# Six more input buffers for the shared expert's last halves, and an earlier split of the second expert weights, in a decoder layer with routed experts

## The edit

Six buffers `xs3_late` hold the inputs of halves 10 to 15. SyncE loads them behind the loads of tiles 24 to 29, and the six `half_load` calls of the tail go. The split of the second expert weights `w2` into high and low parts is done in one piece of four steps, where two steps stood; the other two had come later, on VectorE behind the tile table. The low part of half 4's hidden values moves ahead of the table on VectorE.

```diff
+LATE = 2 * EARLY + 4
+        xs3_late = sb("xs3_late", [P, HALVES - LATE, KD, HB])
+        def half_input(n):
+
+            return xs3[:, n % 2] if n < LATE else xs3_late[:, n - LATE]
...
+            def late_load(i):
+                if i == 0:
+                    sp.wait_ge(xpv_done, 2 * B)
+                b, h = divmod(LATE + i, 2)
+                sp.dma_start(xs3_late[:, i], x_turned[b, :, :, h * HB:(h + 1) * HB]
+                             ).then_inc(xs3_late_in, 16)
...
                 if n in (2 * META, 2 * META + 1):
                     half_load(2 * EARLY + 2 + n - 2 * META)
+                if 3 * META <= n < 3 * META + HALVES - LATE:
+                    late_load(n - 3 * META)
...
             for b in range(3):
                 results_load(b)
-            half_load(10)
             for b in range(3, 5):
                 results_load(b)
-            half_load(11)
             for b in range(5, B):
                 results_load(b)
-            half_load(12)
             half_out(0)
             half_out(1)
-            half_load(13)
             half_out(2)
             half_out(3)
-            half_load(14)
             half_out(4)
             half_out(5)
-            half_load(15)
...
             def shared_hi(n):
                 b, h = divmod(n, 2)
-                act.wait_ge(xs3_in[h], 16 * (b + 1))
+                if n < LATE:
+                    act.wait_ge(xs3_in[h], 16 * (b + 1))
+                else:
+                    act.wait_ge(xs3_late_in, 16 * (HALVES - LATE))
...
-                               xs3[:, h].rearrange("p k s -> p (k s)"), ACT.Copy
+                               half_input(n).rearrange("p k s -> p (k s)"), ACT.Copy
...
             shared_hi(4)
-            weights_hi(1, 0)
-            weights_hi(1, 1)
+            for i in range(4):
+                weights_hi(1, i)
             row_norm(B - 1, 1)
...
             router_exp(B - 1)
-            weights_hi(1, 2)
-            weights_hi(1, 3)
...
             shared_lo(4)
-            weights_lo(1, 0)
-            weights_lo(1, 1)
+            for i in range(4):
+                weights_lo(1, i)
...
             dve.tensor_copy(zero_i[:], next_row[0:1, :]).then_inc(zero_done, 1)
+            shared_hidden_lo(4)
...
-            weights_lo(1, 2)
-            weights_lo(1, 3)
             shared_add(3)
-            shared_hidden_lo(4)
             shared_hidden_lo(5)
```

More of the change, by code:

```diff
@@ L241, in decoder_layer @@
         l2_done = sem("l2_done"); yt_done = sem("yt_done")
-        xs3_in = [sem(f"xs3_in{i}") for i in range(2)]
+        xs3_in = [sem(f"xs3_in{i}") for i in range(2)]; xs3_late_in = sem("xs3_late_in")
         xsh_done = sem("xsh_done"); xsl_done = sem("xsl_done")
@@ L1714, in shared_lo @@
                 dve.tensor_tensor(xs2[1][:, h].rearrange("p k s -> p (k s)"),
-                                  xs3[:, h].rearrange("p k s -> p (k s)"),
+                                  half_input(n).rearrange("p k s -> p (k s)"),
                                   xs2[0][:, h].rearrange("p k s -> p (k s)").bitcast(F32),
```

## The program it belongs to

```python
x = x + self_attention(layernorm(x))            # 16 heads of 16
x = x + softmax(layernorm(x) @ ctx.T / 16) @ ctx   # 64 context rows in each batch
h = layernorm(x)                                # 4096 tokens of 256
logits = h @ w_router.T                         # 8 experts
weight, expert = top_k(softmax(logits), 2); weight /= sum(weight)
moe = sum over the two of weight * (square(relu(h @ w1[expert].T)) @ w2[expert].T)
shared = square(relu(h @ ws1.T)) @ ws2.T        # hidden size 512
out = x + shared + moe
```

## Where the time went without the edit

| What | Value |
| --- | --- |
| Median of 3 runs | 947.94 us (944.91 to 949.83) |
| Profiled execution | 944.41 us, span 942.6 us |
| TensorE busy (PE) | 854.0 us, 91% |
| VectorE busy (DVE) | 657.2 us, 70% |
| ScalarE busy (ACT) | 591.8 us, 63% |
| Mean granted clock of TensorE | 0.966 |
| Loads of half inputs (xs<-x_turned) | 16 of 256 KB, 5.9 us to landing (median) |

### Its profile

The page is one execution under the profiler, slowest core; times in us unless marked ns, Lnnn a source line. Parts: engine busy times, 40 slices in busy tenths (PEclk is TensorE's granted clock), DMA queues, the critical chain, the costliest instruction groups (busy, mean ns, idle before and its releaser), DMA issues. The chain is left out here.

```text
span 942.6 us, 17677 instructions
## 1 busy us (share of the span) xinstructions
PE 854.0 (91%) x5232; PEld 514.9 (55%) x5232; DVE 657.2 (70%) x1551; ACT 591.8 (63%) x1259; POOL 320.9 (34%) x325
## 2 busy tenths in 40 slices
PE   4599999989999999999999999989966999999887
PEld 2223324435444443533543444436965999999887
DVE  4678687687878878777777787784673566664445
ACT  3236676666666667666666756887552677776544
POOL 1103211220264155126326303316365445554310
PEclk9679999999999999999999999999987899999989
DMA  3724942123135133314514513205322555453992
GB/s 115 175 53 119 206 108 69 51 85 75 48 119 97 37 96 104 78 51 131 89 42 133 121 47 133 77 13 147 128 80 68 152 155 140 142 142 109 262 249 92
DMA packets 103938, 102.15 MB, mean 108 GB/s; under 512 B 26646, under 2 KB 97558, under 8 KB 103574
## 3 DMA queue, kind: packets, MB, share of 16 engines
q1 hardware_dynamic: 91046, 78.93, 32.7%
q0 software_dynamic: 12800, 22.10, 8.4%
HBM read 59.68 MB, written 41.24 MB: 107 GB/s over the span
## 5 line engine op out<-in xcount | busy, mean ns | idle before, releaser
L1411 DVE TENSOR_REDUCE mneg<-bank 128x1 f32<-128x512 f32 x512 | 335.5, 682 | 110.3 <-PE bank L619 108.0
L1124 ACT ACTIVATE probs<-bank 128x512 f32<-128x512 f32 x512 | 284.1, 602 | 192.9 <-PE bank L674 191.3
L619 PE MATMUL bank<-KS,QS 96*128 96x512 bf16 x512 | 201.9, 396 | 25.8 <-DVE mneg L1411 15.4
L674 PE MATMUL bank<-QS,KS 98*128 98x512 bf16 x512 | 195.4, 384 | 2.0 <-ACT probs L1124 1.7
L687 PE MATMUL bank<-probs,VO 128*32 128x512 f32 x1024 | 136.4, 604 | 7.2 <-ACT o_sb L1070 6.7
L674 PEld LDWEIGHTS bank<-QS,KS 98*128 98x128 bf16 x512 | 50.5, 99 | 137.9 <-ACT probs L1124 74.6
L619 PEld LDWEIGHTS bank<-KS,QS 96*128 96x128 bf16 x512 | 50.1, 98 | 116.4 <-DVE mneg L1411 80.0
L2029 POOL DMA_INDIRECT y_rows<-yt,mt x72 | 69.0, 958 | 76.8 <-ACT yt L1307 76.5
L1962 POOL DMA_INDIRECT x_rows<-xn,rows_i x64 | 66.2, 1034 | 46.8 <-DVE rows_i L1619 28.7
L851 PE MATMUL bank<-ws,hs 128*128 128x256 f32 x384 | 56.4, 309 | 18.2 <-DVE hs L1724 16.9
L851 PE MATMUL bank<-w,xT 128*128 x432 | 71.7, 303 | 0.2 <-DVE xT L1865 0.2
(11 more groups left out here) (128 smaller groups left out, 1265.2 us busy)
## 6 DMA issues: line engine op xcount, KB each, us to landing
qk_parts<-parts SPq DMA_DIRECT2D x32, 384.0 KB, 2.5
QS<-qk_parts SPq DMA_DIRECT2D x192, 64.0 KB, 3.1
KS<-qk_parts SPq DMA_DIRECT2D x192, 64.0 KB, 3.2
xt<-x_rows SPq DMA_DIRECT2D x72, 128.0 KB, 2.1
xs<-in_x SPq DMA_DIRECT2D x8, 512.0 KB, 6.4
x_turned<-xrT SPq DMA_DIRECT2D x8, 512.0 KB, 4.5
w<-in_w_t SPq DMA_DIRECT2D x2, 2048.0 KB, 10.2
xs<-x_turned SPq DMA_DIRECT2D x16, 256.0 KB, 5.9
```

The source lines that it names most:

```text
L619: pe.matmul(bank[4 + n % 2][:], QS[par][0:KS_ROWS, m, q * P:(q + 1) * P], KS[par][0:KS_ROWS, m, :], start=True, stop=True).then_inc(mx_rea ...
L674: pe.matmul(bank[n % NSB][:], KS[par][0:KM_ROWS, h, kb * P:(kb + 1) * P], QS[par][0:KM_ROWS, h, :], start=True, stop=True).then_inc(s_read ...
L1124: act.activation(probs[:, s % 2, j, :], bank[(GH * s + j) % NSB][:], ACT.Exp, scale=HD ** -0.5).then_inc(exp_done, 1)
L1411: dve.tensor_reduce(mneg[:, g % 2, m % GH * TB + q:m % GH * TB + q + 1], bank[4 + n % 2][:], AX.X, ALU.max, negate=True).then_inc(max_done, 1)
```

## On the chip

The edit hardly moved the run time (-0.47%).

| | Before | After |
| --- | --- | --- |
| Median | 947.48 us (943.27 to 951.04, 20 runs) | 942.24 us (936.38 to 946.29, 20 runs) |
| Ratio | | 0.9953, 95% interval 0.9938 to 0.9968 |
| Profiled execution, span | 944.41 us, 942.6 us | 944.33 us, 942.5 us |
| TensorE idle for the low part of a half's hidden values | 16.9 us | 8.5 us |
| TensorE idle for a tile's rows | 8.4 us | 13.8 us |

The change is 4.5 us faster by the ratio (0.0047 x 947.5) and 5.2 us by the medians. The two profiled executions took the same time. That of before lies 3 us under its median and that of after 2 us over its own, and 2.6 us of the difference were there before the change acts: the first scatter of batch 6's rows started at 674.84 us before and at 677.46 us after. So the two traces are compared stage by stage, not by their ends.

What follows compares the result with a forecast made beforehand. TensorE was taken to set the pace in the tail. Gains of 5.4 + 1.5 + 0.5 less 1.5 us gave 5.9, rounded up to 6.5 us; 947.94 - 6.5 gave 941.4 us, range 937.5 to 945.5 us.

Steps and rivals of the forecast that it cites:

- Half 12's input: In the tail, TensorE's 3.82 us wait and the 1.59 us of slow block behind it go: 5.4 us gained.
- small waits and blocks: In the tail, small waits behind half 12 go too, so the 5.9 us sum is rounded up to 6.5 us.
- The stall for the expert results: In the tail, the 2.91 us stall remains, but six 256 KB loads fewer compete with the results: 1.5 us gained.
- Ahead of the tiles: Before the first tile, ending the 8.59 us wait only lengthens the wait for rows: zero or at most 1 us gained.
- The small gain that was expected of GpSimd: Ahead of the tiles, VectorE is quieter while GpSimd scatters rows: at most 1 us gained, 0.5 us in the sum.
- The loads among the tiles: Within the expert tiles, six loads in a row in SyncE's queue, in front of tile loads: 1.5 us lost.

Runs made afterwards that it cites:

- the new order alone: Only the earlier `w2` split and half 4's earlier low part, late inputs still loaded in the tail, against the kernel before: 946.37 us against 945.78 us, ratio 0.9990.

## Looking back

### Why the prediction was right, and where its terms were off

**The main cause.** The kernel became 4.5 us faster (ratio 0.9953, 0.9938 to 0.9968; 942.24 us median against 947.48 us) because the tail no longer waits for the input of half 12. Before, ScalarE idled 9.96 us for it and TensorE 3.82 us behind that, with a block of 4.63 us instead of 3.04 us after it. With the change, from half 6 to the end took 69.33 us instead of 75.65 us. Half 12's load stood behind the eight loads of the expert results and took 17.3 us to land. With the buffers and their loads alone, without the new order, the kernel was 3.1 us faster than before (ratio 0.9967) and its tail 7.9 us shorter, some 1.5 us of which came from a block that ran at the full clock behind the wait for the results; with the new order alone the wait stayed (ScalarE idled 9.98 us) and the time did not measurably change (ratio 0.9990, 0.9973 to 1.0006). The loads, moved among the expert tiles, took back some 3.5 us of this gain, an estimate from seven traces.

**Half 12's input: right.** The prediction took 5.4 us for the wait of TensorE and the slow block behind it. The whole tail of the trace came out 6.3 us shorter: this 5.4 us, 0.3 us at the wait for the results, and 0.6 us in small waits and blocks, for which the prediction had rounded its sum up by as much.

**The stall for the expert results: kept, and less relieved than predicted.** The prediction kept this stall and took 1.5 us off it because fewer transfers compete. It shrank from 2.91 to 2.61 us, and its slow block stayed (4.61 and 4.62 us). The results were issued all at once from 876.93 us, and VectorE's wait for the first ones ended at 897.97 us, 21.0 us later; before it was 21.4 us (870.70 to 892.06 us). With the loads left in the tail and only the new order, it was 20.5 us (872.58 to 893.08 us) and the stall 2.05 us, so no run shows that the loads held the results up; only three of the six had been issued at all when the first results came. The term of 1.5 us had nothing behind it. The stall goes by changing when VectorE needs the results: with all these additions one half later TensorE has no gap there, the tail takes 65.03 us, and the time is 937.78 us (ratio 0.9912).

**Ahead of the tiles: right.** The prediction counted at most 1 us for the shorter wait of TensorE for half 4's low part, since the first tile waits for its rows anyway. The 8.59 us wait shrank to 0.42 us, with 4.04 us for half 5's low part behind it, and the wait for the first tile's rows grew from 2.32 to 6.37 us. The stage up to tile 21 became 1.4 us shorter in this pair of traces and 0.4 us with the new order alone. The small gain that was expected of GpSimd is seen in its scatters: before, the one beside VectorE's weight split took 2.58 us and the next, beside half 4's low part, 1.49 us; after, the longest, beside half 5's low part, took 2.12 us, and the eight together 8.85 instead of 9.84 us. The Trainium skill's page "SBUF — State Buffer", section "Who interferes with whom", says that a VectorE instruction with two inputs in SBUF contends with a GpSimd instruction that reads SBUF. The traces agree in part: the long scatters each ran beside such a subtraction, while the others of the last batch took 0.96 or 0.97 us. But one of those, at 702.16 us in the kernel after, took 0.96 us although VectorE was subtracting half 4's low part, so not every overlap costs time.

**The loads among the tiles: direction right, size too small.** The prediction took 1.5 us for them. Tiles 21 to 71 took 94.08 us before and 99.11 us with the change. Over the traces of seven kernels, the four with loads there took 96.86 to 99.11 us and the three without 93.76 to 95.33 us, so the cost is some 3.5 us, estimated from the means of the two groups. The term was mis-sized from its row. The 0.92 us wait for a tile's rows that it took as the price of two loads came at tile 17, whose own load (issued at 755.22 us) stood behind one of them only (753.91 us); the other was issued at 756.19 us, behind it. And two things were left out: tile loads are issued only just ahead of their use there, so a load between them (2.18 us between two tile loads, against the 1.85 to 1.9 us that TensorE needs for a tile) makes TensorE wait, and a wait of 2.12 us was followed by matmuls at the slower clock. The late loads that stood there took 4.8 and 4.9 us to land, and the tile load before the 2.12 us wait, issued at 779.97 us, gave its rows after 4.7 us, where the one before took 2.7 us (777.79 to 780.47 us); so the longest wait came from a slow transfer and not only from a late issue. That six loads stood in a row was not the cause: with the same loads on every fourth tile that stage took 98.67 us and the ratio was 0.9953 again. With the loads issued ahead of the tiles it took 93.76 us and the kernel 938.56 us (ratio 0.9925). How much of the 3.5 us is SyncE's time for issuing and how much the 1.5 MB of traffic was not told apart.

**The sum.** 6.5 us was forecast and 4.5 us measured. The terms that were too good, 1.5 us for the results and 2 us too little for the tiles, outweigh what the tail gave beyond its 5.4 us. With the measured sizes the sum is 6.3 us for the tail and 0.4 to 1.4 us ahead of the tiles, less 3.5 us within them: 3.2 to 4.2 us, inside the interval of the measured gain (3.0 to 5.9 us). The two terms were off by over 3 us together, and the time still lies inside the range of 937.5 to 945.5 us, which is 8 us wide. The measured 0.47% (0.32 to 0.62%) stands on the border of the 0.5% to which a chance of 0.72 was given.

### What to carry to other kernels

Count an early load twice: once for the wait that it ends, and once for the stage into which it is moved, where a queue that issues its own loads only just in time has no room for it; spreading it did not help here, an idle stretch of the queue did. A wait on the path is removed only as far as the next wait on the same path allows, so look there first: the 8.6 us ahead of the tiles were worth almost nothing, and moving VectorE's additions of the expert results behind the work that TensorE needs was worth 2.7 to 4.3 us of the tail.

### What was not expected of the hardware

In these traces the clock after a short idle time is not settled by the length of that time. After a wait of 2.61 and one of 2.68 us for the expert results TensorE's next 24 matmuls took 4.62 and 4.51 us; after waits of 2.54 and 2.60 us in two other kernels they took 3.14 and 3.13 us, and a wait of 2.05 us in a third was followed by 4.64 us. The granted clock reads 0.83 in the ten microseconds around the slow block and 1.00 around the fast one, a mix of the two levels 1.2 and 2.4 GHz. The Trainium skill's page "TensorE: Matmul & The Clock Gate", section "What's actually happening", states that the clock has only these two levels. The traces agree as far as they can: a granted clock of 0.83 over ten microseconds and a block of 4.6 us, between 3.04 us and twice that, both fit a stretch that ran partly at either level. So 1.5 us of a stall's price may come or not, between kernels that otherwise wait the same.

Two executions of the same work also drift apart early: the first scatter of batch 6 started between 674.8 and 677.5 us in the seven traces, ahead of the first instruction that the kernels order differently.
